# An attention and feed-forward kernel: VectorE's operations on two SBUF tiles are moved to other engines or into a PSUM bank, and the places of its steps are laid anew

**Profiler page.** The page is one execution under the profiler, slowest core; times in us unless marked ns, Lnnn a source line. Parts: engine busy times, 40 slices in busy tenths (PEclk is TensorE's granted clock), DMA queues, the critical chain, the costliest instruction groups (busy, mean ns, idle before and its releaser), DMA issues.

```text
span 1935.8 us, 34495 instructions
## 1 busy us (share of the span) xinstructions
PE 1693.8 (88%) x13248; PEld 900.9 (47%) x13248; DVE 1335.9 (69%) x2219; ACT 900.2 (47%) x1807; POOL 1107.5 (57%) x794
## 2 busy tenths in 40 slices
PE   4786988899888998989988998989979899889879
PEld 2232324554354544555345543545435553555346
DVE  3767648785687757886587856877578875878333
ACT  2363555435553554525554354535555255543522
POOL 1253485736675475736767366754757357673742
PEclk9686888999999998999999998999989999999979
DMA  4742051112511034021421125110340104111000
GB/s 129 153 127 86 14 107 56 36 28 34 124 34 40 15 61 107 24 53 19 103 62 36 28 34 129 30 40 15 61 108 24 54 14 91 52 36 29 11 1 23
DMA packets 109398, 107.85 MB, mean 56 GB/s; under 512 B 38297, under 2 KB 87833, under 8 KB 108209
## 3 DMA queue, kind: packets, MB, share of 16 engines
q1 hardware_dynamic: 107186, 105.37, 22.4%
q10 hardware_dynamic: 2048, 0.27, 0.1%
HBM read 46.58 MB, written 8.41 MB: 28 GB/s over the span
## 4 chain that ended last, share of the span: by engine, by line
PE 54%; DVE 17%; issue 6%; POOL 6%; ACT 4%; DMA 0%; ACTq 0%; SPq 0%; DVEq 0%; POOLq 0%
PE work L802 11%; PE score_a L709 8%; PE work L820 7%; PE score_b L725 6%; DVE negmax L1042 6%; PE attn L737 5%; PE work L757 4%; PE attn L743 4%; POOL acc L1161 4%; PE work L682 3%; DVE xn L1010 2%; DVE den L1054 2%; PE work L785 2%; PE work L670 2%; ACT probs L891 2%
## 5 line engine op out<-in xcount | busy, mean ns | idle before, releaser
L1042 DVE TENSOR_REDUCE negmax<-score_a 128x1 f32<-128x512 f32 x1024 | 675.2, 681 | 318.7 <-PE score_a L709 311.5
L891 ACT ACTIVATE probs<-score_b 128x512 f32<-128x512 f32 x1024 | 593.6, 597 | 528.5 <-PE score_b L725 522.0
L709 PE MATMUL score_a<-k_stack,q_stack 99*128 99x512 f16 (+1 forms) x1024 | 406.3, 402 | 97.3 <-DVE negmax L1042 83.1
L1144 POOL TENSOR_TENSOR acc<-probs 128x1024 f32<-128x1024 f32 x128 | 305.8, 2409 | 298.7 <-PE work L757 224.8
L725 PE MATMUL score_b<-q_stack,k_stack 100*128 100x512 f16 (+1 forms) x1024 | 399.5, 393 | 26.5 <-ACT probs L891 20.2
L1193 POOL TENSOR_TENSOR hid<-hraw,hid 128x256 f16<-128x256 f32 x192 | 132.7, 694 | 198.0 <-ACT hid L936 197.4
L709 PEld LDWEIGHTS score_a<-k_stack,q_stack 99*128 99x128 f16 (+1 forms) x1024 | 100.5, 98 | 282.2 <-DVE negmax L1042 176.6
L1161 POOL TENSOR_TENSOR acc<-acc,probs 128x1024 f32<-128x1024 f32 x96 | 223.9, 2354 | 0.0
L802 PE MATMUL work<-x3T,wg 128*128 128x256 f16 x1536 | 200.9, 274 | 0.0
L802 PE MATMUL work<-x3T,wu 128*128 128x256 f16 x1536 | 199.2, 272 | 0.0
L820 PE MATMUL work<-wd,hid 128*128 128x512 f16 x768 | 184.4, 379 | 0.0
(11 more groups left out here) (81 smaller groups left out, 1827.2 us busy)
## 6 DMA issues: line engine op xcount, KB each, us to landing
k_stack<-pqT SPq DMA_DIRECT2D x192, 128.0 KB
q_stack<-pqT SPq DMA_DIRECT2D x96, 128.0 KB
xin<-in_x SPq DMA_DIRECT2D x32, 256.0 KB, 7.4
res<-in_x SPq DMA_DIRECT2D x8, 1024.0 KB, 5.8
v_ctx<-in_ctx SPq DMA_DIRECT2D x8, 1024.0 KB, 6.1
keyT<-in_ctx_kT SPq DMA_DIRECT2D x32, 256.0 KB, 3.3
out<-res SPq DMA_DIRECT2D x32, 256.0 KB, 2.0
q_stack<-actT SPq DMA_DIRECT2D x96, 64.0 KB
```

The costliest lines, as they stand in the source:

```text
L709: nc.tensor.matmul(score_a[:, n % 2, :], q_stack[0:K_MAX[x_], g, j, P * t:P * (t + 1)], k_stack[0:K_MAX[x_], g, j, :], start=True, stop=Tr ...
L891: nc.scalar.activation(probs[:, kt, j, :], score_b[:, n % 2, :], ACT.Exp, scale=(1.0 / (SP_ * SP_ * DH ** 0.5), 1.0 / CA_SCORE)[x_]).then_ ...
L1042: nc.vector.tensor_reduce(negmax[:, g % 2, T * j + t:T * j + t + 1], score_a[:, n % 2, :], AX_X, ALU.max, negate=True).then_inc(max_done, 1)
L1144: nc.gpsimd.tensor_tensor(acc[:, j:j + 2], probs[:, 0, j:j + 2], probs[:, 1, j:j + 2], ALU.add).then_inc(sums, 1)
```

**Old kernel.**

| Engine | busy us | share of the span |
|---|---|---|
| PE (TensorE matmul) | 1693.8 | 88% |
| DVE (VectorE) | 1335.9 | 69% |
| POOL (GpSimd) | 1107.5 | 57% |
| ACT (ScalarE) | 900.2 | 47% |

**Reference program.**

```python
# x (8, 512, 512), ctx_2048 (8, 512, 1024), itok (8, 1) lengths, all weights given
def layernorm(x, eps=1e-05):
    return (x - mean(x)) / sqrt(var(x) + eps)            # over the last axis

def self_attention(x, Wv, bv, Wo, bo):                   # 16 heads of 32
    q = k = v = heads(einsum('bsd,ed->bse', x, Wv) + bv)
    a = softmax(einsum('bhqd,bhkd->bhqk', q, k) / sqrt(32))
    return einsum('bsd,ed->bse', merge(einsum('bhqk,bhkd->bhqd', a, v)), Wo) + bo

def cross_attention(memory, query, b, seq_len):          # keys, values: halves of memory
    logits = einsum('bhqd,bhkd->bhqk', heads(query) * 32 ** -0.5, heads(k_mem)) + b
    logits = logits + -1e12 * (1 - valid(seq_len))
    return merge(einsum('bhqk,bhkd->bhqd', softmax(logits), heads(v_mem)))

def ffn(x, w_gate, w_up, w_down):                        # 512 -> 1536 -> 512, weights * 1/127
    return (silu(x @ wg.T) * (x @ wu.T)) @ wd.T

x = x + self_attention(layernorm(x), Wv, bv, Wo, bo)
x = x + cross_attention(ctx_2048, layernorm(x), L0_xattn_b, itok)
x = x + ffn(layernorm(x), w_gate, w_up, w_down)
```

**Patch.** The three normalizations run on ScalarE as `Identity` with scale `rs` and bias `off`; VectorE negates the mean and adds EPS to the variance, and GpSimd makes `rs` and `off`. The keys are scaled in place on ScalarE, and GpSimd subtracts their high part. The self attention's denominators stay in their `work` bank: VectorE inverts them there, multiplies by `attn_raw` there and subtracts the fold's high part from there, which frees the bank. The third sums of the self attention leave VectorE: GpSimd makes them in groups 1 to 3, and the last group of the cross attention leaves its sum in two tiles. Many places are moved, and the feed-forward's tanh, product and high part have places of their own. The diff without declarations of tiles and semaphores:

```diff
--- before.py
+++ after.py
@@ -50,19 +50,19 @@
 Q_LAST_TILE = (1, 2, 3)
 LAG = 2
 LATE = 3
-OUT_AT = 35
+OUT_AT = 33
 OUT_AT_MID = 33
-THIRD = 13
-DENOM_MID = 22
-FOLD = 7
-PROJ_AT = 11
+THIRD = 12
+DENOM_MID = 23
+FOLD = 6
+PROJ_AT = 13
 FIRST_FFN = 27
 LOAD_X = 22
 ADD_BO = (26, 28, 30, 36)
-LN1_AT = 40
+LN1_AT = 48
 LN1_STATS = (0, 1, 2, 3)
 LN1_RSTD = 9
-LN1_SCALE = (12, 14, 16, 18)
+LN1_SCALE = (13, 14, 15, 16)
 LN3_AT = 15
 LN3_SCALE = 4
 LN3_STEP = 1
@@ -70,11 +70,17 @@
 LEVEL_MID = 210
 ROOM = 400
 NORM2 = 6
-FOLD_MID = 8
-LN2_STATS, LN2_SCALE = 1, 4
-
-
-SUMS = {SA: "nndd", CA: "pppp"}
+TANH, SILU, HIDDEN = 1, 1, 3
+SUM_FIRST = 8
+SUM_LAST = 16
+BACK = 4
+KEYS_AT = 7
+EVAC = 18
+FOLD_MID = 7
+LN2_STATS, LN2_SCALE = 2, 4
+
+
+SUMS = {SA: "nppp", CA: "pppn"}
 
 
 def max_sequence(x):
@@ -134,7 +140,8 @@
     for hf in (0, 1):
         for m in range(MH):
             out.append((GATE_UP, [(0, ("gate_up", b, hf, m, 0))]))
-            out.append((GATE_UP, [(0, ("gate_up", b, hf, m, 1)), (1, ("silu", b, hf, m)), (2, ("hidden", b, hf, m))]))
+            out.append((GATE_UP, [(0, ("gate_up", b, hf, m, 1)), (TANH, ("tanh", b, hf, m)),
+                                  (SILU, ("silu", b, hf, m)), (HIDDEN, ("hidden", b, hf, m))]))
         for t in (2 * hf, 2 * hf + 1):
             for m in range(0, MH, 3):
                 out.append((DOWN, [(0, ("down", b, hf, t, (m, m + 1, m + 2)))]))
@@ -165,20 +172,21 @@
 
                 for kt in range(T):
                     put(at + HG * (kt | 1) + HG - 1 + LAG, AFTER, ("values", b, x, g, kt))
-                put(at + 18, AFTER, ("evacuate", b, x, g))
-                put(at + 8, OTHER, ("sum_first", b, x, g, 0), ("sum_first", b, x, g, 2))
+                put(at + EVAC, AFTER, ("evacuate", b, x, g))
+                put(at + SUM_FIRST, OTHER, ("sum_first", b, x, g, 0), ("sum_first", b, x, g, 2))
                 for j in range(0, HG, 1 if SUMS[x][g] == "d" else 2):
                     if SUMS[x][g] != "n":
                         put(at + THIRD + j, OTHER, ("sum_third", b, x, g, j))
-                put(at + (18 if SUMS[x][g] == "n" else 16), OTHER, ("sum_last", b, x, g, 0), ("sum_last", b, x, g, 2))
+                put(at + (18 if SUMS[x][g] == "n" else SUM_LAST), OTHER, ("sum_last", b, x, g, 0), ("sum_last", b, x, g, 2))
                 last = x == SA and g == G - 1
                 d = at + (DENOM_MID if last else UNITS + HG + HG - 1 + LAG)
                 put(d, AFTER, ("denom", b, x, g))
-                put(d + 1, AFTER, ("den_copy", b, x, g))
                 if x == SA:
                     for q in range(T):
-                        put(d + 2 + q, OTHER, ("divide", b, g, q))
-                    put(d + (FOLD_MID if last else FOLD), OTHER, ("fold", b, g))
+                        put(d + 1 + q, OTHER, ("divide", b, g, q))
+                    fold = d + (FOLD_MID if last else FOLD)
+                    put(fold, OTHER, ("fold", b, g))
+                    put(fold + 1, OTHER, ("fold_lo", b, g))
                     for k in range(KD):
                         put(at + out_slot(g, k), OTHER, ("out_proj", b, g, k))
                     done = at + out_slot(g, KD - 1) + 1
@@ -188,9 +196,10 @@
                     put(at + norm2_slot(g), OTHER, ("norm", 2, b, g))
                     put(at + norm2_slot(g) + 1, OTHER, ("norm_lo", 2, b, g))
                 else:
-                    put(d + 3, OTHER, ("back_d", b, g))
-                    put(d + 4, OTHER, ("back_r", b, g), ("back_o", b, g))
-                    put(d + 5, OTHER, ("back_add", b, g))
+                    put(d + 1, AFTER, ("den_copy", b, x, g))
+                    put(d + BACK, OTHER, ("back_d", b, g))
+                    put(d + BACK + 1, OTHER, ("back_r", b, g), ("back_o", b, g))
+                    put(d + BACK + 2, OTHER, ("back_add", b, g))
 
         if b > 0:
             put(sa_slot(b, 3), OTHER, ("load_v", b))
@@ -200,7 +209,7 @@
         if b + 1 < B:
             put(sa_slot(b, 5), OTHER, ("load_ordered", b + 1))
         for g in range(G):
-            put(sa_slot(b, 6 + 8 * g), OTHER, ("keys", b, g))
+            put(sa_slot(b, KEYS_AT + 8 * g), OTHER, ("keys", b, g))
             put(sa_slot(b, UNITS * (g + 1) + 1), AFTER, ("stack_keys", b, g))
 
         for part, tile in enumerate(Q_LAST_TILE):
@@ -257,7 +266,7 @@
             for later, step in piece:
                 put(slot + later, FFN if later == 0 else OTHER, step)
             counted = slot if begins else counted
-            for n in range(counted, slot + (2 if ends else 1)):
+            for n in range(counted, slot + (SILU + 1 if ends else 1)):
                 held[n] += 1
             counted = slot + 1
             room -= weight
@@ -297,8 +306,8 @@
     kind = step[0]
     if kind == "norm_lo":
         return ("norm",) + step[1:]
-    if kind == "divide":
-        return None
+    if kind == "fold_lo":
+        return ("denom", step[1], SA, step[2])
     ends = {"proj_add": "proj", "proj_lo": "proj_t", "shift_row": "shift", "back_r": "back_d", "back_add": "back_o",
             "out_add": "out_proj", "silu": "gate_up", "den_copy": "denom", "down_add": "down"}
     return (ends[kind],) + step[1:] if kind in ends else None
@@ -421,7 +430,8 @@
         bst = sb("bst", [P, 3, T, 6], F32)
         mv = sb("mv", [P, 3, T, 2], F32)
         rs = sb("rs", [P, 3, T], F32)
-        powers = sb("powers", [P, 2, T], F32)
+        off = sb("off", [P, 3, T], F32)
+        powers = sb("powers", [P, T], F32)
         gate = sb("gate", [P, B], F32)
         lens_i = sb("lens_i", [P, B], I32)
...
@@ -520,11 +532,13 @@
             for step in order:
                 do(step[0], step)
 
+        def chain_count(ln, b, tile):
+
+            return T * b + tile + 1 if ln == 2 else 2 * b + tile // 2 + 1 if ln == 3 else b + 1
+
         def rstd_count(ln, b, tile):
 
-            if ln == 2:
-                return 3 * (T * b + tile + 1)
-            return 2 * (2 * b + tile // 2 + 1) if ln == 3 else 2 * (b + 1)
+            return (3 if ln == 2 else 2) * chain_count(ln, b, tile)
 
         def normalized(ln, t):
 
...
@@ -778,7 +792,7 @@
                     key = step[:3]
                     if k == 0:
                         claim(key)
-                        pe.wait_ge(div_used, use(b, SA, t) + 1)
+                        wait_released(pe, ("denom", b, SA, t))
                         if b == 0 and t == 0:
                             pe.wait_ge(w_lo, 2)
                     for n, (a, c) in enumerate(((0, 0), (0, 1), (1, 0))):
@@ -845,6 +859,20 @@
                     src = work[:, w.bank(step), :].rearrange("p (k s) -> p k s", k=KD)
                     dst = (x3T if ln == 3 else actT)[:, 0, :, P * t:P * (t + 1)]
                     nc.scalar.activation(dst, src, ACT.Copy, scale=SX).then_inc(norm_hi[ln], 1)
+                elif kind == "scale":
+                    _, ln, b, t = step
+                    act.wait_ge(rstd[ln], rstd_count(ln, b, t))
+                    if ln != 1 and (ln, b, t) in xn_before:
+
+                        ln_, b_, t_ = xn_before[(ln, b, t)]
+                        act.wait_ge(norm_t[ln_], T * b_ + t_ + 1)
+                    src, dst = (xin if ln == 1 else res[b % 2])[:, t, :], normalized(ln, t)
+                    if ln == 2:
+
+                        src = src.rearrange("p (g j d) -> p g j d", g=G, j=HG)
+                        dst = dst.rearrange("p (g d j) -> p g j d", g=G, j=HG)
+                    nc.scalar.activation(dst, src, ACT.Identity, bias=off[:, ln - 1, t:t + 1],
+                                         scale=rs[:, ln - 1, t:t + 1]).then_inc(normed[ln], 1)
                 elif kind == "proj_t":
                     _, b, t = step
                     act.wait_ge(projt_done, T * b + t + 1)
@@ -910,21 +938,22 @@
                     key = ("denom", b, x_, g)
                     act.wait_ge(denom_done, use(b, x_, g) + 1)
 
-                    need(act, back_d, G * b + (g if x_ == CA else 0))
-                    need(act, div_done, G * b + (g if x_ == SA else G))
+                    need(act, back_d, G * b + g)
                     nc.scalar.activation(den[:], work[:, w.bank(key), :], ACT.Copy).then_inc(work_free[w.bank(key)], 1)
                 elif kind == "fold":
                     _, b, g = step
                     act.wait_ge(div_done, G * b + g + 1)
                     act.wait_ge(proj_done, T * (b + 1))
-                    nc.scalar.activation(folded(0, g), attn_div[:].rearrange("p (j k b) -> p j k b", j=HG, k=KD),
-                                         ACT.Copy).then_inc(div_hi, 1)
+                    src = work[:, w.bank(("denom", b, SA, g)), :].rearrange("p (j k b) -> p j k b", j=HG, k=KD)
+                    nc.scalar.activation(folded(0, g), src, ACT.Copy).then_inc(div_hi, 1)
                 elif kind == "keys":
                     _, b, g = step
                     act.wait_ge(key_in, 16 * (G * b + g + 1))
```

(91 more changed lines are left out.)

**Predicted.** The prediction took TensorE as the steady part's bound: about a third of 11.2 us of waits regained, 3.7 us a batch, 26 us over seven batches, 1939 - 26 = 1913, taken as 1917 us for queueing and a longer bank hold; range 1886 to 1948.

**Effect.** Faster: a run takes 3.4% less time than it did.

The kernel after the change takes 1871.62 us (median, 1870.67 to 1873.28), against 1938.27 us for the kernel before: the ratio is 0.9657 (95% interval 0.964 to 0.9674), 66.7 us less. The profiled execution has a span of 1868.9 us, and a granted TensorE clock of 0.961 of full speed, 0.944 before.

What follows compares the result with a forecast made beforehand.

Steps and rivals of the forecast that it cites:

- TensorE is the bound, and only its idle time can be won: Steady batch, 580 to 810 us: TensorE busy 209.1 of 230 us, so lightening VectorE wins at most 20.9 us.
- the sum: Whole kernel: 3.7 us a batch over seven batches, 26 us; 1939 - 26 = 1913, taken as 1917 us.
- the 3.7 that were forecast: Each batch: TensorE gets back about a third of 11.2 us of waits for row maxima and normalizations, 3.7 us.
- Waits for maxima and normalizations fall by a third: Self attention's score matmuls and transposes: waits of 12.8 and 9.7 us in two batches fall by about a third.
- The gain comes in the seven batches with feed-forward work beside them: Seven batches with feed-forward work beside them: TensorE regains 3.7 us in each, 26 us in all.
- VectorE gets some 17 us a batch free: VectorE, two batches: 45.9 us removed, 10.9 us of PSUM-input operations added; 35 us less, some 17 a batch.
- ScalarE takes the normalizations at 0.6 us each: ScalarE, each batch: 12 normalizations at about 0.6 us each, against 117 us idle.
- the forecast's small addition for their queueing on ScalarE: Whole kernel: 1917 instead of 1913 us, for normalizations queueing behind ScalarE's exponentials and the denominator's bank held longer.
- The longer hold of the denominator's bank and the later sums of GpSimd: Strongest opposing case: feed-forward pieces, transposes and denominators delayed, 2 us a batch, giving 1955 us; slower by over 0.2%: 0.23.

**Why the prediction was too low in its gain.**

The forecast was faster, at 1917 us with a range of 1886 to 1948; the kernel takes 1871.62 us, outside it. The main cause of the gain: VectorE no longer stands still behind GpSimd. Before, its operations on two SBUF tiles, and its normalizations, were held for some 85 us in all (an estimate, from what lies above the shortest operation of each kind); single ones lasted up to 2.77 us, with the row maxima queued behind them, and TensorE was first idle and then at a lower clock. With the keys' low part alone moved off VectorE the kernel before took 1901.14 us, 35.4 of the 66.7 us. Two controls in the finished kernel show that the hold costs the time and not the load. A spare VectorE operation of 689 ns with one SBUF tile in, at each of the 96 normalizations, left the kernel at 1874.79 us, 3.2 us above the change; one with two SBUF tiles, for whose result nobody waits, lasted 1451 ns in the mean and took it to 1946.14 us, slower than the kernel before.

By the Trainium skill, page "SBUF — State Buffer", section "Who interferes with whom", a VectorE instruction with two SBUF inputs contends with a GpSimd instruction that reads SBUF, one with at most one SBUF input outside the two-port modes does not, and whichever issues second blocks. This case's traces agree: 683 to 696 ns for the spare operation with one tile against 676 to 2889 for the one with two, and each of the latter over 0.9 us ended 0.55 us after a GpSimd operation did. The same section lists `tensor_scalar` among the operations that can enter a two-port mode and contend; the normalization, which is one, took 515 to 2768 ns here, and each of over 0.9 us that read `res` ended 0.28 to 0.50 us after a GpSimd operation did.

Point by point:

- *TensorE is the bound, and only its idle time can be won: at most 20.9 us a batch.* This is the step that failed: the sum put the gain in TensorE's busy time at nothing, without a reason, though the stretch that it read had a granted clock of 0.97 and not 1. In one steady batch of 227.2 us, idle time fell by 4.1 us, close to the 3.7 that were forecast, and TensorE's busy time fell by 4.7 us with the same work (206.7 to 202.0), 3.9 of them in the stretch between the attentions, where the granted clock rose from 0.79 to 1.00. After two waits for row maxima there, of 2.45 and 2.21 us, the granted clock was 0.79 and then 0.57 of full speed, a mixture of its two levels of 1.2 and 2.4 GHz; the self attention's first matmuls ran in them. Over the run, busy time fell by 32.9 us with the same 13248 matmuls, and idle time by 34.0. TensorE paid for its waits twice here, and only the first payment was in the sum, at 26 us.
- *Waits for maxima and normalizations fall by a third.* So they did over the run, from 83.1 to 55.5 us and from 46.2 to 30.9. No working stood behind the third. The place was not seen: 6.8 of that batch's 8.8 us came from one stretch of 24.3 us between the attentions, where the keys' low part was held for some 1.1 us (1.73 against 0.63 for the shortest). With the keys alone moved to GpSimd the kernel before took 1901.14 us, 35.4 us less, and the stretch 17.4 us. The sum had counted the keys as 8.7 us of VectorE time in two batches.
- *The gain comes in the seven batches with feed-forward work beside them, at 3.7 us each.* Too few, and too little each. The six steady batches from the second to the seventh gave 45.1 us, 7.5 each, and the launch's start and first batch 23.1: the self attention's first copy of `attn` came at 92.8 us (86.3 after), the second batch's at 303.2 (280.1 after). The last batch lost 1.3. Start and first batch were not in the sum at all.
- *VectorE gets some 17 us a batch free.* Nearly: 15.2 in that steady batch (166.7 to 151.6). The sum left out the normalizations of the input, which go too, and the negated means and added EPS, which come.
- *ScalarE takes the normalizations at 0.6 us each.* Mis-sized: 0.81 us for those of the input and 1.08 in the mean for the others (0.80 to 0.81 for the half that writes contiguously, 1.28 to 1.44 for the half that writes with a stride of four elements). It had the room, and the forecast's small addition for their queueing on ScalarE had a ground: in the middle part of that batch TensorE waited 3.0 us for them, 0.5 before. With them back on VectorE the kernel took 1921.02 us, 49.4 us more.
- *The longer hold of the denominator's bank and the later sums of GpSimd could cost 2 us a batch.* No such loss in sum; it was not tried by itself. What was given back, 2.7 us a batch, lies in the middle part: 0.7 of it is busy time, with nine more matmuls there, and 2.0 idle time; its causes were not taken apart. A new wait of TensorE, 19.7 us over the run for the feed-forward's step `hraw` that frees a bank, is of the kind that was feared; whether the denominator's bank makes it stays open. Against it, its wait for the fold, now on VectorE and no longer on GpSimd, fell from 13.4 to 2.0 us.
- *The places were left out of the sum.* Alone, on the engines of before, they gave 1935.02 us against 1936.59, nothing. Yet with the new engines and the old places the kernel took 1912.17 us, 40.6 more than the change. With the engines of before, the new places took the hold off the stretch between the attentions (18.0 us instead of 24.3), but the input's normalizations, eight places later, met it (542 to 1494 ns in the median). With the old places under the new engines TensorE waited 57.5 us for the normalizations on ScalarE, against 30.9. Which constant makes most of the 40.6 us is open.

The shares don't add: the keys alone gave 35.4 us, the normalizations' return cost 49.4, the old places' 40.6, and the whole was 66.7. The keys' part lies in the stretch between the attentions (17.4 us against 24.3), the other two in the self attention (79.5 us in one batch, and 72.9 to 76.2 in the steady ones, against 69.7 after the change). How they add up was not tried, nor were the division in the bank and the third sums alone.

**What to carry to other kernels.**

Look at the shortest against the mean duration of each VectorE group: where the mean is far above, and shapes and strides are the same, see whether the long ones end just after an operation of another engine, here 0.55 us after GpSimd's. Then the engine is held, and what queues behind it pays, even if nobody waits for the held result. Move such operations to ScalarE, or give one operand a PSUM bank, before tuning places: here new places under the held operations only chose who was held. And price a wait of TensorE with the slower matmuls after it, here about as much again.

**What was not expected of the hardware.**

An operation without readers cost its hold nearly one for one: 74 us of standing still on an engine that was busy for 69% of the span made the kernel 71 us slower. The hold is seen on both sides, and the order decides: with the spare two-tile operations, the 31 of GpSimd's sums into `acc` that began while one of them was under way took 2.80 us in the median, the 13 that had begun before one 2.35, and the others 2.36. And one operation moved, the keys' low part, took the window between the attentions from a granted clock of 0.79 to 1.00.
